# Context attention of a residual stack: one exponential per head from three PSUM banks, and a second bank for the shared uses

## The chip, the cores and the metric

The kernel runs on one core of a Trainium2 chip. Its time is device time in microseconds (us) of one execution. The kernel before was run three times: median 2140.26 us, lowest 2139.30, highest 2146.31. Smaller is better.

## The reference, cut to what matters

A stack of eight sublayers works on x of 4 batches x 512 tokens x 256 features. The change touches the two context attentions (`L0_xcond` and `L1_xcond`, 16 heads of 16 features each, with the same context for both):

```python
q = split_heads(layernorm(x) @ Wq.T + bq)
k = split_heads(ctx @ Wk.T + bk)
v = split_heads(ctx @ Wv.T + bv)
scores = einsum('bhqd,bhkd->bhqk', q, k) * tau + delta
p = softmax(scores / sqrt(16), axis=-1)
x = x + merge_heads(einsum('bhqk,bhkd->bhqd', p, v)) @ Wo.T + bo
```

Between the two attentions stands the sublayer `L0_ffn`, whose part here is one more layer normalisation added to x (lift and gain below). Everything after the attentions (a mixture of experts, a causal attention, two more sparse mixtures) is unchanged.

## The kernel before, in words

The function `context_attention_phase` (L1432 to L1918) does both context attentions as one stream of eight jobs, one for each pair of layer and batch. The order of the work is written out by hand: each step is put at a slot number (`order.put`, L1447 to L1488), a job owns 64 slots, steps of neighbouring jobs interleave, and after sorting every engine walks through the same list and does its own part of each step. The engines meet by semaphores only. TensorE (PE) takes its queue strictly in this order, so a wait of one step holds up all that stand behind it.

A job has 64 units, one for each of 16 heads and 4 tiles of 128 tokens. The main steps of a job:

- **max** (64, one a slot; L1590 on PE, L1812 on VectorE, DVE). A bf16 matmul makes the scores of 128 queries against 512 keys for one head in PSUM bank 0 or 1 in turn. VectorE reduces it to the row maximum. The matmul of unit u waits for the reduction of unit u-2.
- **split_max** (L1889 to L1891 on GpSimd, POOL) and **turn** (L1597 on PE, L1747 and a DMA of L1752 on ScalarE, ACT), four a job, one for every four heads: the maxima are turned into rows and laid below the queries, so that the second product already has the maximum subtracted.
- **score** (L1611, 24 slots behind the max). In the kernel before a step has two heads: two bf16 matmuls into two neighbouring banks, 4 and 5 or 6 and 7. ScalarE takes the exponential of both with one instruction of 1024 columns (L1760) into `probs`. The pair s waits on PE for the exponential of the pair s-2.
- **value** (16 a job, L1625). Every four units, four fp32 products of probabilities and values run side by side on four column strips of the array and accumulate in bank 3. Each fp32 product shows as two records, so a value step has eight. After every fourth, ScalarE copies bank 3 out (L1767), and **select** (L1634 on PE, L1820 and L1822 on VectorE) turns it and divides by the sums.
- **back** (L1641, copied by L1772) and **outp** (L1649, added by L1828 on VectorE): the output projection, twice a job each.
- For the next job: **apply** (L1712 on ScalarE, four instructions) and **turn_n** (L1657, copied by L1719); **kmul/kout** (L1672, L1724), **qmul/qout** (L1681, L1731) and **v** (L1689, L1739), each in two halves c = 0 and 1. GpSimd splits q and k into three bf16 parts (L1839 to L1845), and the sync engine's DMAs spread them. For layer 1 there are also **lift** (L1704 on ScalarE) and **gain** (L1899 to L1901 on GpSimd), and a longer root on GpSimd. **fold** (L1664, L1805) and **bias** (L1907) belong to the bias of the output.

The nine kinds turn, select, back, outp, turn_n, fold, v, kout and qout share one PSUM bank, number 2. `take_bank` (L1560 to L1566) makes PE wait until the use just before has been read out:

```python
if used[0]:
    last = shared[used[0] - 1]
    pe.wait_ge(freed[last[0]], upto(*last))
```

Slots of the shared uses, modulo the 64 of a job: turn 2.9, back 5.3, kmul 8 and 9, select 12.3, turn_n 14 and 17, turn 18.9, select 28.3, qmul 31 and 32, turn 34.9, back 37.3, v 39, outp 42.3, select 44.3, outp 48.3, turn 50.9, kmul 52 and 53, qmul 55 and 56, v 58, select 60.3. A value step closes each group of four slots. Of ScalarE's long work, apply stands at slot 62.0, just before the score step of slot 62.1, and lift at 19.0, between the score steps of 18.1 and 20.1, behind the turn of 18.9.

The causal attention later in the kernel (`causal_phase`, L1921) is not changed. It already takes its exponentials one head at a time (L2325) from three banks in turn, with two shared banks.

Of the kernel before, what the change touches and what calls it, by code (L numbers as in the profile page):

```python
# [18 lines left out]
P = 128  # L19
# [1412 lines left out]
def context_attention_phase(nc, m, layers, loaded, x_rows, late, last):  # L1432
# [8 lines left out]
    UNITS, PAIRS_OF = H * NT, H * NT // 2  # L1441
    LAG = HG * NT + 8
    BANK_M, BANK_O, BANK_P = 2, 3, 4
# [4 lines left out]
    for j, (l, b) in enumerate(jobs):  # L1448
        at = UNITS * j
        if l > 0:  # L1450
            for n, slot in enumerate((-133, -131)):
                order.put(at + slot + 0.5, "stat1", j, n)
            order.put(at - 127.5, "root1", j)
            order.put(at - 109, "lift", j)
            order.put(at - 108, "gain", j)
        if b == 0:
            order.put(at - 60, "fold", j)
        for n, slot in enumerate((-84, -81)):
            order.put(at + slot + 0.5, "stat", j, n)
# [12 lines left out]
        for u in range(UNITS):  # L1472
            order.put(at + u, "max", j, u)
        for g in range(NG):
            order.put(at + HG * NT * (g + 1) - 0.9, "split_max", j, g)
            order.put(at + HG * NT * (g + 1) + 2.9, "turn", j, g)
            order.put(at + LAG + 7 + 16 * g + 13.3, "select", j, g)
        for s in range(PAIRS_OF):
            order.put(at + LAG + 2 * s + 0.1, "score", j, s)
        for v in range(NG * NT):  # L1480
            order.put(at + LAG + 7 + 4 * v + 0.2, "value", j, v)
        for c in range(DC):
            order.put(at + LAG + 45 + 32 * c + 0.3, "back", j, c)
            order.put(at + (106, 112)[c] + 0.3, "outp", j, c)
# [8 lines left out]
            ("qf", [P, S], F32), ("kf", [P, S], F32), ("qp", [P, 3, S], BF16), ("kp", [P, 3, S], BF16), ("probs", [P, 4, 2, S], F32), ("ot", [P, 2, S], F32),  # L1493
# [8 lines left out]
    with Stage(nc, "ctxat", sems, bufs) as (block, k):  # L1502
# [3 lines left out]
        bank = m.ps[:, BANK_M, :]  # L1506
        KROWS, QROWS = 16 * (len(PAIRS) + 1), 16 * len(PAIRS)

# [3 lines left out]
        def last_score(j, c):  # L1512
            return upto("score", j, PAIRS_OF // DC * (c + 1) - 1)
# [43 lines left out]
        def _(pe):  # L1557
            used = [0]

            def take_bank(*use):  # L1560

                assert shared[used[0]] == use
                if used[0]:
                    last = shared[used[0] - 1]
                    pe.wait_ge(freed[last[0]], upto(*last))
                used[0] += 1  # L1566
# [8 lines left out]
            for kind, j, n in STEPS:  # L1575
# [17 lines left out]
                elif kind == "turn":  # L1593
                    pe.wait_ge(k["maxdone"], upto("split_max", j, n))
                    take_bank(kind, j, n)
                    for t in range(NT):
                        ins = nc.tensor.matmul(bank[0:2 * HG, t * P:(t + 1) * P],  # L1597
                                               k["mp"][:, t].rearrange("p a j -> p (a j)"), m.ident_b[:],
                                               start=True, stop=True)
                    ins.then_inc(k["turned"], 1)  # L1600
                elif kind == "score":
                    g, t, i = n // 8, n // 2 % NT, n % 2 * 2
                    if n % 8 == 0:
                        pe.wait_ge(k["mrow"], 16 * upto("turn", j, g))
                    u = order.number[(kind, j, n)]
                    if u >= 2:
                        pe.wait_ge(k["exped"], u - 1)
                    for a in range(2):
                        h = g * HG + i + a
                        c = h // HALF  # L1610
                        ins = nc.tensor.matmul(m.ps[:, BANK_P + 2 * (u % 2) + a, :],  # L1611
                                               k["ks"][0:ROWS, half(j, c), h % HALF, t * P:(t + 1) * P],
                                               k["qs"][0:ROWS, half(j, c), h % HALF, :], start=True, stop=True)
                    ins.then_inc(k["scored2"], 1)
                elif kind == "value":
# [4 lines left out]
                    pe.wait_ge(k["exped"], upto("score", j, 2 * n + 1))  # L1620
# [3 lines left out]
                    for i in range(HG):  # L1624
                        ins = nc.tensor.matmul(m.ps[HP * i:HP * (i + 1), BANK_O, :],  # L1625
                                               k["v"][:, j % 2, t, g * HG + i, :],
                                               k["probs"][:, (2 * u + i // 2) % 4, i % 2, :],
                                               start=(t == 0), stop=(t == NT - 1))
                    ins.then_inc(k["valued"], 1)
                elif kind == "select":  # L1630
                    pe.wait_ge(k["o_out"], upto(kind, j, n))
                    take_bank(kind, j, n)
                    for t in range(NT):
                        ins = nc.tensor.transpose(bank[:, t * P:(t + 1) * P],  # L1634
                                                  k["ot"][:, n % 2, t * P:(t + 1) * P], m.ident[:])
                    ins.then_inc(k["selected"], 1)
                elif kind == "back":
                    pe.wait_ge(k["divided"], upto("select", j, 2 * n + 1))
                    take_bank(kind, j, n)
                    for t in range(NT):  # L1640
                        ins = nc.tensor.transpose(bank[:, t * P:(t + 1) * P], m.y[:, t, n * P:(n + 1) * P],  # L1641
                                                  m.ident[:])
                    ins.then_inc(k["backed"], 1)
                elif kind == "outp":
                    pe.wait_ge(k["back_out"], upto("back", j, DC - 1))
                    take_bank(kind, j, n)
                    for t in range(2):
                        for c in range(DC):
                            ins = nc.tensor.matmul(bank[:, t * D:(t + 1) * D],  # L1649
                                                   k["on"][:, c, (2 * n + t) * P:(2 * n + t + 1) * P], w.o[:, c, :],  # L1650
                                                   start=(c == 0), stop=(c == DC - 1))
                    ins.then_inc(k["outed"], 1)
                elif kind == "turn_n":
                    pe.wait_ge(k["applied"], upto("apply", j))
                    take_bank(kind, j, n)
                    for t in range(NT):
                        ins = nc.tensor.transpose(bank[:, t * P:(t + 1) * P], m.n[:, t, n * P:(n + 1) * P],  # L1657
                                                  m.ident[:])
                    ins.then_inc(k["turned_n"], 1)
                elif kind == "fold":  # L1660
                    need_weights(l)
                    take_bank(kind, j, n)
                    for c in range(DC):
                        ins = nc.tensor.matmul(bank[:, 0:D], w.bvc[:, c:c + 1].to_broadcast([P, P]), w.o[:, c, :],  # L1664
                                               start=(c == 0), stop=(c == DC - 1))
                    ins.then_inc(k["folded"], 1)
                elif kind == "kmul":
# [4 lines left out]
                    ins = nc.tensor.matmul(bank, w.k[:, i, c * P:(c + 1) * P], m.ct[:, b, i, :], start=(i == 0),  # L1672
# [3 lines left out]
                elif kind == "qmul":  # L1676
# [4 lines left out]
                    ins = nc.tensor.matmul(bank, w.q[:, i, c * P:(c + 1) * P], m.nt[:, i, PAD:PAD + S],  # L1681
# [3 lines left out]
                elif kind == "v":  # L1685
                    take_bank(kind, j, n)
                    for t in range(2):
                        for c in range(DC):
                            ins = nc.tensor.matmul(bank[:, t * D:(t + 1) * D],  # L1689
# [5 lines left out]
        def _(act):  # L1695
            for kind, j, n in STEPS:
# [18 lines left out]
                elif kind == "turn_n":  # L1715
# [3 lines left out]
                    nc.scalar.activation(m.nt[:, n, PAD:PAD + S], bank, ACT.Copy).then_inc(k["nt_out"], 1)  # L1719
                elif kind == "kout":  # L1720
# [3 lines left out]
                    nc.scalar.activation(k["kf"][:], bank, ACT.Identity, bias=w.bk[:, n:n + 1])\  # L1724
                        .then_inc(k["kout"], 1)
                elif kind == "qout":
# [4 lines left out]
                    nc.scalar.activation(k["qf"][:], bank, ACT.Identity, bias=k["bqs"][:, l, b, n:n + 1],  # L1731
                                         scale=k["tq"][:, b:b + 1]).then_inc(k["qout"], 1)
                elif kind == "v":
# [3 lines left out]
                    elif j == 0:  # L1737
                        act.wait_ge(k["vset"], 1)
                    nc.scalar.activation(k["v"][:, j % 2, 2 * n:2 * n + 2, :, 0:DK],  # L1739
                                         bank.rearrange("p (t h i) -> p t h i", t=2, h=H), ACT.Copy)\  # L1740
                        .then_inc(k["vout"], 1)
                elif kind == "turn":
# [4 lines left out]
                    nc.scalar.activation(k["mt"][:, u % 2, :], bank[0:2 * HG, :], ACT.Copy).then_inc(k["turn_out"], 1)  # L1747
# [6 lines left out]
                elif kind == "score":  # L1754
                    u = order.number[(kind, j, n)]
                    act.wait_ge(k["scored2"], u + 1)
                    if u >= 4:
                        act.wait_ge(k["valued"], u // 2 - 1)
                    at = BANK_P + 2 * (u % 2)
                    nc.scalar.activation(k["probs"][:, u % 4, :, :], m.ps[:, at:at + 2, :], ACT.Exp)\  # L1760
# [7 lines left out]
                elif kind == "back":  # L1768
                    act.wait_ge(k["backed"], upto(kind, j, n))
                    if j:  # L1770
                        act.wait_ge(k["outed"], upto("outp", j - 1, DC - 1))
                    nc.scalar.activation(k["on"][:, n, :], bank, ACT.Copy).then_inc(k["back_out"], 1)  # L1772
# [3 lines left out]
        def _(dve):  # L1776
# [4 lines left out]
            for kind, j, n in STEPS:  # L1781
# [18 lines left out]
                elif kind == "fold":  # L1800
# [4 lines left out]
                    v.tensor_tensor(k["bo"][:, l, :], bank[:, 0:D], layers[l].bo[:], ALU.add).then_inc(k["fold_out"], 1)  # L1805
# [9 lines left out]
                elif kind == "select":  # L1815
                    dve.wait_ge(k["selected"], upto(kind, j, n))
                    if j and n == 0:
                        dve.wait_ge(k["backed"], upto("back", j - 1, DC - 1))
                    rows = bank.rearrange("p (t j i) -> p t j i", t=NT, j=HG)
# [4 lines left out]
                elif kind == "outp":  # L1824
# [3 lines left out]
                    v.tensor_tensor(x, x, bank.rearrange("p (t d) -> p t d", t=2), ALU.add).then_inc(k["added"], 1)  # L1828
# [974 lines left out]
```

## Time and profile before

| | us |
|---|---|
| median of three runs | 2140.26 |
| lowest, highest | 2139.30, 2146.31 |
| the profiled execution | 2145.86 |
| its span in the profile | 2144.3 |
| PE busy, of the span | 1617.1 (75%) |
| DVE busy | 925.9 (43%) |
| ACT busy | 732.4 (34%) |
| POOL busy | 672.1 (31%) |

The context attention stream takes up the part of the span from about 45 us to 677 us. PE is the TensorE's matmul row, PEld its weight loads. A row of the timeline has the start, the time from the first start to the last end of the merged instructions, the engine, the line, the operation with output and inputs, how many were merged (x2), and in brackets how long the engine had been idle and which instruction's end released it. Matmuls are pipelined: two of 0.38 us that start 0.22 us apart show as one row of 0.60 us. A group of the lines' view has the summed busy time, the mean of one in ns, then the idle time before them with the releasers.

### The profile page before, as it was taken

What the parts mean: (1) busy time and instruction counts of PE and PEld (TensorE: products, weight loads), DVE (VectorE), ACT (ScalarE), POOL (GpSimd) and SP (SyncE); (2) the same over time, 40 slices, a digit from 0 to 9 for tenths busy, and PEclk for the clock granted to TensorE, in tenths of its full rate; (3) what the DMA queues carried; (4) which work ended last, traced back from release to release, by engine and by line L of the source; (5) the groups of instructions that cost most, each with busy time, mean ns of one, the idle gap of its engine ahead of it and who ended that gap; (6) DMA issues with size and microseconds to landing.
All of it is one profiled execution on the core that took longest, in us unless ns stands there. A gap on an engine that the chain in (4) does not pass through costs nothing. (4 is left out here: it accounts for less than half of the span.)

```text
span 2144.3 us, 25843 instructions
## 1 busy us (share of the span) xinstructions
PE 1617.1 (75%) x8296; PEld 992.3 (46%) x8296; DVE 925.9 (43%) x2500; ACT 732.4 (34%) x1298; POOL 672.1 (31%) x1150
## 2 busy tenths in 40 slices
PE   5798988989996879368789861999999322337993
PEld 3333333333333556244444441888888322235772
DVE  3466666666674644325566751101111456530011
ACT  2365665665564124124545540222222000001210
POOL 3533554463200634435243213221220122205102
PEclk9899999999998889578899985999999655558997
DMA  5633123132403435153242202565564010105432
GB/s 165 90 49 61 31 43 49 31 55 37 61 2 117 59 89 129 50 59 60 41 70 31 41 21 79 187 201 178 189 200 150 25 30 30 30 10 167 148 111 86
DMA packets 155045, 174.78 MB, mean 82 GB/s; under 512 B 30632, under 2 KB 138717, under 8 KB 154913
## 3 DMA queue, kind: packets, MB, share of 16 engines
q1 hardware_dynamic: 138113, 145.13, 28.6%
q0 software_dynamic: 14208, 25.53, 4.7%
q10 hardware_dynamic: 2592, 2.49, 0.4%
q8 instruction: 68, 1.11, 0.2%
q14 instruction: 64, 0.52, 0.1%
HBM read 111.00 MB, written 23.36 MB: 63 GB/s over the span
## 5 line engine op out<-in xcount | busy, mean ns | idle before, releaser
L1812 DVE TENSOR_REDUCE ctxat_mx<-banks 128x1 f32<-128x512 f32 x512 | 334.0, 687 | 190.1 <-PE banks L1590 189.5
L1760 ACT ACTIVATE ctxat_probs<-banks 128x1024 f32<-128x1024 f32 x256 | 261.0, 1023 | 177.1 <-PE banks L1611 172.2
L1061 ACT ACTIVATE mx_hidden<-banks,mx_b 128x256 f32<-128x256 f32 (+1 forms) x248 | 120.9, 487 | 444.5 <-PE banks L1036 444.5
L1048 PE MATMUL banks<-mx_w,mx_hidden 128*128 128x256 f32 (+1 forms) x1120 | 251.2, 382 | 4.0 <-ACT mx_hidden L1061 1.2
L1036 PE MATMUL banks<-mx_xt,mx_w 128*128 128x256 f32 (+1 forms) x992 | 236.9, 397 | 9.0 <-DMA mx_b<-in_m_b 9.0
L1048 PEld LDWEIGHTS banks<-mx_w,mx_hidden 128*128 128x128 f32 (+1 forms) x1120 | 202.8, 184 | 46.2 <-ACT mx_hidden L1061 10.2
L1036 PEld LDWEIGHTS banks<-mx_xt,mx_w 128*128 128x128 f32 x992 | 189.8, 192 | 51.3 <-issue 13.4
L1590 PE MATMUL banks<-ctxat_ks,ctxat_qs 99*128 99x512 bf16 x512 | 190.1, 390 | 29.9 <-DVE ctxat_mx L1812 25.5
L2413 DVE TENSOR_REDUCE causal_mx<-banks 128x1 f32<-128x128 f32 (+3 forms) x256 | 119.4, 487 | 116.3 <-PE banks L2175 113.4
L1611 PE MATMUL banks<-ctxat_qs,ctxat_ks 101*128 101x512 bf16 x512 | 154.9, 384 | 3.2 <-DMA ctxat_qs<-ctxat_mt 2.6
L969 POOL DMA_INDIRECT mx_xg<-tokens,mx_ids x70 | 68.7, 981 | 270.7 <-PE banks L1022 217.4
L1590 PEld LDWEIGHTS banks<-ctxat_ks,ctxat_qs 99*128 99x128 bf16 x512 | 49.4, 97 | 202.8 <-DVE ctxat_mx L1812 146.2
L2325 ACT ACTIVATE causal_probs<-banks 128x512 f32<-128x512 f32 (+3 forms) x256 | 105.2, 437 | 109.5 <-PE banks L2198 99.3
L1625 PE MATMUL banks<-ctxat_probs,ctxat_v 128*32 128x512 f32 x1024 | 137.3, 608 | 0.4 <-ACT ctxat_probs L1760 0.4
L1070 DVE COPY mx_xt<-banks 128x512 f32<-128x512 f32 (+1 forms) x31 | 22.5, 726 | 263.4 <-PE banks L1022 263.4
L1081 DVE TENSOR_TENSOR mx_res<-banks,mx_b 128x256 f32<-128x256 f32 (+1 forms) x70 | 29.7, 424 | 232.0 <-PE banks L1048 232.0
L125 PE MATMUL banks<-ident,n 128*128 128x128 f32 x64 | 15.7, 427 | 142.7 <-DVE n L116 142.7
L2173 PE MATMUL banks<-causal_ks,causal_qs 96*128 96x128 bf16 (+3 forms) x256 | 85.7, 337 | 32.4 <-DVE causal_mx L2413 29.1
L2196 PE MATMUL banks<-causal_qs,causal_ks 98*128 98x512 bf16 (+3 forms) x256 | 81.8, 324 | 9.9 <-ACT causal_probs L2325 6.8
L125 PEld LDWEIGHTS banks<-ident,n 128*128 128x128 f32 x64 | 12.3, 217 | 145.2 <-DVE n L116 145.0
L1611 PEld LDWEIGHTS banks<-ctxat_qs,ctxat_ks 101*128 101x128 bf16 x512 | 50.0, 99 | 61.2 <-issue 22.5
L1889 POOL TENSOR_SCALAR ctxat_mp<-ctxat_mx 128x16 bf16<-128x16 f32 x32 | 8.2, 255 | 223.4 <-DVE ctxat_mx L1812 223.3
(515 smaller groups left out, 2648.0 us busy)
## 6 DMA issues: line engine op xcount, KB each, us to landing
mx_w<-in_m_w SPq DMA_DIRECT2D x62, 1024.0 KB, 6.9
ctxat_ks<-ctxat_kp SPq DMA_DIRECT2D x96, 128.0 KB
ctxat_qs<-ctxat_qp SPq DMA_DIRECT2D x96, 128.0 KB, 4.6
results<-mx_res SPq DMA_DIRECT2D x62, 128.0 KB, 1.8
causal_ks<-causal_kp SPq DMA_DIRECT2D x48, 128.0 KB, 4.6
causal_qs<-causal_qp SPq DMA_DIRECT2D x48, 128.0 KB, 7.0
results<-expert_res SPq DMA_DIRECT2D x46, 128.0 KB, 2.2
mx_b<-in_m_b SPq DMA_DIRECT2D x31, 128.0 KB, 7.2
```

The lines of the kernel that those rows point to most:

```text
L1036: ins = nc.tensor.matmul(m.ps[:, 2 + n % 4, 0:rows], k["w1"][:, i % 2, c, f * P:(f + 1) * P], k["xt"][:, i % 2, c, :], start=(c == 0), sto ...
L1048: ins = nc.tensor.matmul(m.ps[0:tiles[t], 6 + u % 2, 0:D], k["hidden"][:, i % 2, f, starts[t]:starts[t] + tiles[t]], k["w2"][:, i % 2, f, ...
L1061: nc.scalar.activation(k["hidden"][:, i % 2, f, :], m.ps[:, 2 + n % 4, 0:rows], ACT.Relu, bias=k["b1"][:, i % 2, f:f + 1]).then_inc(k["rel ...
L1590: nc.tensor.matmul(m.ps[:, u % 2, :], k["qs"][0:ROW_MAX, half(j, c), h % HALF, t * P:(t + 1) * P], k["ks"][0:ROW_MAX, half(j, c), h % HALF ...
L1611: ins = nc.tensor.matmul(m.ps[:, BANK_P + 2 * (u % 2) + a, :], k["ks"][0:ROWS, half(j, c), h % HALF, t * P:(t + 1) * P], k["qs"][0:ROWS, h ...
L1625: ins = nc.tensor.matmul(m.ps[HP * i:HP * (i + 1), BANK_O, :], k["v"][:, j % 2, t, g * HG + i, :], k["probs"][:, (2 * u + i // 2) % 4, i % ...
L1760: nc.scalar.activation(k["probs"][:, u % 4, :, :], m.ps[:, at:at + 2, :], ACT.Exp)\
L1812: v.tensor_reduce(k["mx"][:, g % 2, n // HG % NT, n % HG:n % HG + 1], m.ps[:, u % 2, :], AX_X, ALU.max)\
L2173: nc.tensor.matmul(m.ps[:, u % 2, 0:wide], k["qs"][0:AT_MAX, half(j, c), h % HALF, t * P:(t + 1) * P], k["ks"][0:AT_MAX, half(j, c), h % H ...
L2196: nc.tensor.matmul(bank[:, q0:S], k["ks"][0:DEEP, half(j, c), h % HALF, q0:q0 + P], k["qs"][0:DEEP, half(j, c), h % HALF, q0:S], start=Tru ...
L2325: nc.scalar.activation(k["probs"][:, u % SLOTS, q0:S], m.ps[:, BANK_P + u % SCORES, q0:S], ACT.Exp)\
L2413: v.tensor_reduce(k["mx"][:, g % 2, n // HG % NT, n % HG:n % HG + 1], m.ps[:, u % 2, 0:first_width(n)], AX_X, ALU.max).then_inc(k["maxed"], 1)
```

## The change

- A score step has one head. There are 64 a job, at slots 24 + s + 0.1. Each writes one of three banks (3, 4 and 5, in turn), waits on PE for the exponential of step s-3, and has its own exponential of 512 columns. `probs` keeps its size, as eight slots of one head in place of four of two.
- The accumulating bank of the value steps moves from 3 to 2, and the shared uses alternate between banks 6 and 7 in the order of the list. `take_bank` waits for the use before the last one.
- VectorE's select step waits in addition for its own division of the select before.
- All other steps, their slots and their instructions stay.

The core of the diff (the replacements of `bank` by `bank_of(kind, j, n)` are all alike, and one stands for them):

```diff
-    UNITS, PAIRS_OF = H * NT, H * NT // 2
+    UNITS = H * NT
     LAG = HG * NT + 8
-    BANK_M, BANK_O, BANK_P = 2, 3, 4
+    BANK_O, BANK_P, BANK_M = 2, 3, 6
+    SCORES, SLOTS = 3, 8
...
-        for s in range(PAIRS_OF):
-            order.put(at + LAG + 2 * s + 0.1, "score", j, s)
+        for s in range(UNITS):
+            order.put(at + LAG + s + 0.1, "score", j, s)
...
-        bank = m.ps[:, BANK_M, :]
+        place_of = {s: n for n, s in enumerate(shared)}
...
+        def bank_of(*use):
+            return m.ps[:, BANK_M + place_of[use] % 2, :]
...
-            return upto("score", j, PAIRS_OF // DC * (c + 1) - 1)
+            return upto("score", j, UNITS // DC * (c + 1) - 1)
...
-                if used[0]:
-                    last = shared[used[0] - 1]
+                if used[0] >= 2:
+                    last = shared[used[0] - 2]
                     pe.wait_ge(freed[last[0]], upto(*last))
...
-                        ins = nc.tensor.matmul(bank[0:2 * HG, t * P:(t + 1) * P],
+                        ins = nc.tensor.matmul(bank_of(kind, j, n)[0:2 * HG, t * P:(t + 1) * P],
...
-                    g, t, i = n // 8, n // 2 % NT, n % 2 * 2
-                    if n % 8 == 0:
+                    g, t, i = n // (HG * NT), n // HG % NT, n % HG
+                    h = g * HG + i
+                    c = h // HALF
+                    if n % (HG * NT) == 0:
                         pe.wait_ge(k["mrow"], 16 * upto("turn", j, g))
                     u = order.number[(kind, j, n)]
-                    if u >= 2:
-                        pe.wait_ge(k["exped"], u - 1)
-                    for a in range(2):
...
+                    if u >= SCORES:
+                        pe.wait_ge(k["exped"], u - SCORES + 1)
+                    nc.tensor.matmul(m.ps[:, BANK_P + u % SCORES, :],
...
-                    pe.wait_ge(k["exped"], upto("score", j, 2 * n + 1))
+                    pe.wait_ge(k["exped"], upto("score", j, HG * n + HG - 1))
...
-                                               k["probs"][:, (2 * u + i // 2) % 4, i % 2, :],
+                                               k["probs"][:, (HG * u + i) % SLOTS, :],
...
-                    if u >= 4:
-                        act.wait_ge(k["valued"], u // 2 - 1)
-                    at = BANK_P + 2 * (u % 2)
-                    nc.scalar.activation(k["probs"][:, u % 4, :, :], m.ps[:, at:at + 2, :], ACT.Exp)\
+                    if u >= SLOTS:
+                        act.wait_ge(k["valued"], u // HG - 1)
+                    nc.scalar.activation(k["probs"][:, u % SLOTS, :], m.ps[:, BANK_P + u % SCORES, :], ACT.Exp)\
...
                     dve.wait_ge(k["selected"], upto(kind, j, n))
+                    if upto(kind, j, n) > 1:
+                        dve.wait_ge(k["divided"], upto(kind, j, n) - 1)
```

## Rows read from the trace of the kernel before

**Rows 1.** Busy time by engine in one stretch (columns named in the head line)

```profile
core 0: us, PE busy (x) PEld busy (x) DVE busy (x) ACT busy (x) POOL busy (x), PEclk, DMA share, GB/s
...
100.00:600.00 500.00, 451.23 (x2340) 174.73 (x2337) 320.13 (x576) 300.85 (x373) 211.00 (x474) 0.99 0.30 46
```

**Rows 2.** Costliest groups of the page: VectorE's maximum and ScalarE's exponential

```profile
L1812 DVE TENSOR_REDUCE ctxat_mx<-banks 128x1 f32<-128x512 f32 x512 | 334.0, 687 | 190.1 <-PE banks L1590 189.5
L1760 ACT ACTIVATE ctxat_probs<-banks 128x1024 f32<-128x1024 f32 x256 | 261.0, 1023 | 177.1 <-PE banks L1611 172.2
```

**Rows 3.** Waits from 100 to 600 us: total us, times, longest

```profile
PE banks L1590 <- DVE ctxat_mx L1812: 18.9, 32, 1.3
PE banks L1689 <- ACT ctxat_qf L1731: 9.4, 7, 1.3
PE banks L1597 <- ACT ctxat_qf L1731: 7.0, 7, 1.0
PE banks L1597 <- POOL ctxat_mp L1891: 5.7, 4, 3.7
...
PEld banks L1689 <- ACT ctxat_on L1772: 3.0, 6, 0.5
```

**Rows 4.** Timeline around one v step of the second half, PE and ACT

```profile
202.00 0.59 PE L1590 MATMUL banks<-ctxat_ks,ctxat_qs 99*128 99x512 bf16 x2
203.94 0.70 PE L1689 MATMUL banks<-a_wv,ct 128*128 128x256 f32 x2 [1.35 <-ACT ctxat_qf L1731]
...
202.20 1.02 ACT L1760 ACTIVATE ctxat_probs<-banks 128x1024 f32<-128x1024 f32 x1 [2.90 <-PE banks L1611]
203.12 0.77 ACT L1731 ACTIVATE ctxat_qf<-banks,ctxat_bqs,ctxat_tq 128x512 f32<-128x512 f32 x1
```

**Rows 5.** Timeline around one turn behind a qout, PE and ACT

```profile
171.16 0.60 PE L1611 MATMUL banks<-ctxat_qs,ctxat_ks 101*128 101x512 bf16 x2
172.76 0.38 PE L1597 MATMUL banks<-ident_b,ctxat_mp 128*8 128x128 bf16 x4 [1.01 <-ACT ctxat_qf L1731]
...
171.85 0.77 ACT L1731 ACTIVATE ctxat_qf<-banks,ctxat_bqs,ctxat_tq 128x512 f32<-128x512 f32 x1
```

**Rows 6.** Timeline of one group of four slots without other steps, PE and DVE

```profile
232.54 0.39 PE L1590 MATMUL banks<-ctxat_ks,ctxat_qs 99*128 99x512 bf16 x1
232.77 0.60 PE L1611 MATMUL banks<-ctxat_qs,ctxat_ks 101*128 101x512 bf16 x2
233.20 0.91 PE L1590 MATMUL banks<-ctxat_ks,ctxat_qs 99*128 99x512 bf16 x2
...
234.38 0.38 PE L1590 MATMUL banks<-ctxat_ks,ctxat_qs 99*128 99x512 bf16 x1
234.69 1.07 PE L1625 MATMUL banks<-ctxat_probs,ctxat_v 128*32 128x512 f32 x8
235.69 0.39 PE L1590 MATMUL banks<-ctxat_ks,ctxat_qs 99*128 99x512 bf16 x1
...
232.97 2.54 DVE L1812 TENSOR_REDUCE ctxat_mx<-banks 128x1 f32<-128x512 f32 x4 [0.63 <-PE banks L1590]
```

**Rows 7.** Timeline of ScalarE around one lift

```profile
231.33 0.59 ACT L1747 ACTIVATE ctxat_mt<-banks 8x512 bf16<-8x512 f32 x1
...
232.67 2.07 ACT L1704 ACTIVATE n<-xs,ctxat_shift,ctxat_rs 128x256 f32<-128x256 f32 x4 [0.76 <-ACT ctxat_mt L1747]
234.65 1.91 ACT L1760 ACTIVATE ctxat_probs<-banks 128x1024 f32<-128x1024 f32 x2
```

**Rows 8.** Exponentials in a row (causal phase, then here), and causal scores' wait for them

```profile
1149.88 2.15 ACT L2325 ACTIVATE causal_probs<-banks 128x512 f32<-128x512 f32 x4 [0.89 <-PE banks L2198]
...
661.26 3.90 ACT L1760 ACTIVATE ctxat_probs<-banks 128x1024 f32<-128x1024 f32 x4 [0.51 <-PE banks L1611]
...
PEld banks L2196 <- ACT causal_probs L2325: 13.8, 21, 3.7
```

**Rows 9.** Timeline of PE at the start and at the end of the stream

```profile
54.36 1.09 PE L1657 MATMUL banks<-ident,n 128*128 128x128 f32 x4 [0.78 <-ACT nt L1719]
...
674.26 1.97 PE L1649 MATMUL banks<-a_wo,ctxat_on 128*128 128x256 f32 x8 [0.87 <-DVE xs L1828]
```

More of the change, by code:

```diff
@@ L1633, in _ @@
                     for t in range(NT):
-                        ins = nc.tensor.transpose(bank[:, t * P:(t + 1) * P],
+                        ins = nc.tensor.transpose(bank_of(kind, j, n)[:, t * P:(t + 1) * P],
                                                   k["ot"][:, n % 2, t * P:(t + 1) * P], m.ident[:])
@@ L1648, in _ @@
                         for c in range(DC):
-                            ins = nc.tensor.matmul(bank[:, t * D:(t + 1) * D],
+                            ins = nc.tensor.matmul(bank_of(kind, j, n)[:, t * D:(t + 1) * D],
                                                    k["on"][:, c, (2 * n + t) * P:(2 * n + t + 1) * P], w.o[:, c, :],
@@ L1663, in _ @@
                     for c in range(DC):
-                        ins = nc.tensor.matmul(bank[:, 0:D], w.bvc[:, c:c + 1].to_broadcast([P, P]), w.o[:, c, :],
+                        ins = nc.tensor.matmul(bank_of(kind, j, n)[:, 0:D], w.bvc[:, c:c + 1].to_broadcast([P, P]), w.o[:, c, :],
                                                start=(c == 0), stop=(c == DC - 1))
@@ L1671, in _ @@
                         take_bank("kout", j, c)
-                    ins = nc.tensor.matmul(bank, w.k[:, i, c * P:(c + 1) * P], m.ct[:, b, i, :], start=(i == 0),
+                    ins = nc.tensor.matmul(bank_of("kout", j, c), w.k[:, i, c * P:(c + 1) * P], m.ct[:, b, i, :], start=(i == 0),
                                            stop=(i == DC - 1))
@@ L1680, in _ @@
                         take_bank("qout", j, c)
-                    ins = nc.tensor.matmul(bank, w.q[:, i, c * P:(c + 1) * P], m.nt[:, i, PAD:PAD + S],
+                    ins = nc.tensor.matmul(bank_of("qout", j, c), w.q[:, i, c * P:(c + 1) * P], m.nt[:, i, PAD:PAD + S],
                                            start=(i == 0), stop=(i == DC - 1))
@@ L1688, in _ @@
                         for c in range(DC):
-                            ins = nc.tensor.matmul(bank[:, t * D:(t + 1) * D],
+                            ins = nc.tensor.matmul(bank_of(kind, j, n)[:, t * D:(t + 1) * D],
                                                    m.ct[:, b, c, (2 * n + t) * P:(2 * n + t + 1) * P], w.v[:, c, :],
@@ L1723, in _ @@
                         act.wait_ge(k["ksplit"], 3 * (upto("ksplit", j, n) - 1))
-                    nc.scalar.activation(k["kf"][:], bank, ACT.Identity, bias=w.bk[:, n:n + 1])\
+                    nc.scalar.activation(k["kf"][:], bank_of(kind, j, n), ACT.Identity, bias=w.bk[:, n:n + 1])\
                         .then_inc(k["kout"], 1)
@@ L1730, in _ @@
                         act.wait_ge(k["qsplit"], 3 * (upto("qsplit", j, n) - 1))
-                    nc.scalar.activation(k["qf"][:], bank, ACT.Identity, bias=k["bqs"][:, l, b, n:n + 1],
+                    nc.scalar.activation(k["qf"][:], bank_of(kind, j, n), ACT.Identity, bias=k["bqs"][:, l, b, n:n + 1],
                                          scale=k["tq"][:, b:b + 1]).then_inc(k["qout"], 1)
@@ L1804, in _ @@
                     dve.wait_ge(k["folded"], upto(kind, j))
-                    v.tensor_tensor(k["bo"][:, l, :], bank[:, 0:D], layers[l].bo[:], ALU.add).then_inc(k["fold_out"], 1)
+                    v.tensor_tensor(k["bo"][:, l, :], bank_of(kind, j, n)[:, 0:D], layers[l].bo[:], ALU.add).then_inc(k["fold_out"], 1)
                 elif kind == "max":
@@ L1827, in _ @@
                     x = m.xs[:, b, 2 * n:2 * n + 2, :]
-                    v.tensor_tensor(x, x, bank.rearrange("p (t d) -> p t d", t=2), ALU.add).then_inc(k["added"], 1)
+                    v.tensor_tensor(x, x, bank_of(kind, j, n).rearrange("p (t d) -> p t d", t=2), ALU.add).then_inc(k["added"], 1)
         @block.gpsimd
```

25 lines of the change are left out of this document (11 added, 14 removed).

## The prediction, made before any run of the changed kernel

> **What bounds the kernel now.** I read the windows first. From 100 to 600 us TensorE is busy 451 of 500 us, VectorE 320, ScalarE 301, GpSimd 211, at full clock (0.99) [rows 1]. TensorE is the first limit of this stretch, but a soft one: the others are far from full. The groups by line give the partners of the stream: 512 maxima of 687 ns on VectorE and 256 double exponentials of 1023 ns on ScalarE, which stand idle 190 and 177 us, nearly all of it waiting for TensorE's matmuls [rows 2]. So a faster exponential is worth nothing. What counts is where TensorE itself stands still, and the list of its waits tells that: for the maxima, for the read-out of q (L1731) ahead of v (L1689) and ahead of turn (L1597), and for the turned maxima of GpSimd [rows 3]. No line of that list has a score matmul waiting for an exponential. The waits for the read-out of q are waits for a bank and nothing else: neither v nor turn reads q.
>
> The sum is made against the profiled execution, 2145.86 us (span 2144.3). That is 5.6 us above the median of the three runs, 2140.26. I move the median by the same difference.
>
> **The second shared bank: what it removes.** A row is one instance of a pattern that comes once a job.
>
> v behind qout, second half (slot 58). Two maxima start at 202.00 at a pitch of .22, so the next step could start at 202.44. v starts at 203.94, just behind the read-out of q, which itself ran from 203.12 behind an exponential of 1.02 [rows 4]. Lost: 1.50. The list has 7 such waits in 500 us [rows 3], one for each job after the first. With two banks v needs the bank of kout, six slots back, long free. Behind it nobody is late: VectorE has reduced both maxima. 7 x 1.50 = 10.5. The first two records of v start .32 apart rather than .22 (a row of .70 for two of .38 is a pitch of .32), which I take for a weight load laid bare by the wait: 7 x .10 = .7.
>
> turn behind qout, first half (slot 34.9). The scores before it allow 171.60, it starts at 172.76 [rows 5], 1.16 lost, of which I leave .09 as the usual start of a turn. What is late next would be GpSimd's maxima or the reduction of two maxima back; GpSimd split them at slot 31, before it began on q, and the reduction ends just in time. 7 x 1.07 = 7.5.
>
> v behind back, first half (slot 39). The weight load waits .5 each, six times [rows 3]. Part of that lies beside the last matmul. Between 0 and .5 I take .34: 6 x .34 = 2.0.
>
> Start of the stream. Up to the first maxima turn_n, q and v wait one for another through the one bank; a second turn_n stands idle .78 for the copy of the first [rows 9], and the first one waits likewise for kout. But from here GpSimd's queue (split of q, root, two splits, bias, split of k, maxima) runs without a gap until the first turn, so only what brings q earlier counts. q comes 1.1 (the start-to-start loss of that turn_n, whose row of 1.09 holds four of .42 at a pitch of .21) + .5 earlier. 1.6.
>
> End of the stream. The last outp waits .87 for VectorE's addition, 1.1 in starts [rows 9]. With one back step behind a turn (.6): 1.7.
>
> Smaller bank waits of the same kind (qmul behind kout, turn behind the copy of turn_n, back behind fold) I put at 2.5 by their share of the 500 us in idle time under .3 us each. Sum of gains: 10.5 + .7 + 7.5 + 2.0 + 1.6 + 1.7 + 2.5 = **26.5 us**.
>
> What stays: turn behind GpSimd's maxima, 5.7 us in four waits, one of them 3.7 [rows 3]. Those chains hang on GpSimd's queue, so the time that TensorE saves inside them is lost again. I counted nothing there.
>
> **Head by head: the order.** The score steps go from pairs to single ones, and this is not free on TensorE, although its matmuls are the same. A group of four slots without other steps shows it [rows 6]. Maximum at 232.54 (call it 0), pair, maximum, then one that waits: the two at 233.20 take .91 rather than .60, so the fourth matmul waited .30 for the first reduction (232.97 to 233.66). Then pair, maximum at 1.84, value at 2.15, next group at 3.15. After the change the second maximum comes earlier (.44), the third still waits until 1.18, and the fourth, which had a pair before it, now has one score. It would be ready at 1.62, but the second reduction ends at 232.97 + .69 + .62 (the four take 2.54, so .62 each behind the first) = 234.28, that is 1.74, and the matmul starts at 1.80. Behind it there is now one more score (.22) before the value step. Value at 1.80 + .22 + .31 = 2.33, next group at 3.33: **.18 slower**. A group pays this where VectorE sets its last maximum: two of sixteen without other work, three with VectorE's division, one with its addition, and a few in part, some seven. 7 x .18 x 8 jobs = 10 us. Bounds: 0, if other stalls hide it, and 16 x .18 x 8 = 23 us.
>
> **Head by head: ScalarE.** Four single exponentials in a row take 2.15 in the causal phase, which is (2.15 - .59)/3 = .52 each with .59 for one of 512 columns [rows 7, 8]. Double ones take (3.90 - 1.02)/3 = .96 [rows 8]. So 256 pairs cost 256 x (1.04 - .96) = 20 us more on an engine with 177 us idle [rows 2]: nothing while TensorE sets the pace. Only the last 24 heads, behind the last maximum, run at ScalarE's pace: 12 x .08 = 1 us.
>
> The Trainium skill speaks against this part: "Advanced Engine Details and Errata", section The Read-Write Bubble, says that the memory latency shows between instructions of ScalarE and advises large tiles, and reads of several PSUM banks by one instruction. The trace agrees on the size, .08 a pair [rows 8]. By that rule alone, with ScalarE as the limit, the sum would be 20 us worse; by the row of its idle time it is not.
>
> **Head by head: the look-ahead.** The score steps had two pairs of banks and now have three single ones. TensorE can be three heads ahead of ScalarE, not four. Where does ScalarE do something else for long? At a lift: the copy of turn at 231.33, four instructions from 232.67, the next exponential at 234.65 [rows 7]. After the change the exponential of the score of slot 19.1 stands behind both (its pair stood before them). The fourth score after it, in the group of rows 6, waits for its end, 234.65 + .59 + .06 = 235.30, and was otherwise due at about 234.1. 1.2 lost, in the four jobs that have a lift beside them: 5 us. At apply (slot 62.0) the next scores are held back by VectorE anyway, so 0. For all other places the nearest row is the causal phase, which already works with three banks: its score loads waited 13.8 us for exponentials in 256 heads [rows 8], so at most 27.6 us for 512. I take 0 for them, as ScalarE has a slot of about 1.1 us for each exponential of .52 here.
>
> VectorE's added wait, for its own division of the select before, has been met 16 slots earlier: 0, and no DMA is moved.
>
> Sum: -26.5 + 10 + 1 + 5 = **-10.5, about -11 us**. 2145.86 - 11 = 2135 for an execution like the profiled one, 2140.26 - 11 = **2129** for the median.
>
> **The rivals.** A measurement of this kernel tells changes over some 0.3% (6.4 us) from none.
>
> Rival 1, the waits only move (27%): TensorE leaves the bank wait and meets the next one, VectorE's reduction or GpSimd's turn, some us later. For it: 18.9 us of waits for maxima in the same stretch [rows 3]. Against it: at v and turn VectorE had caught up. Half of the large terms, 9 us, would come back: 2138, no measurable change. The Trainium skill's page "TensorE: Matmul & The Clock Gate" (section HAM oscillation) reports that double buffering in PSUM gave no further gain in its kernel; here the bank waits are visible in the list.
>
> Rival 2, score steps wait for exponentials (9%), and the kernel gets slower: one bank less of look-ahead, at every copy or DMA of ScalarE. Price up to 27.6, of which 5 are counted: +22, giving 2151. The page on the read-write bubble above belongs here: it too would make ScalarE late. It decides from 11 us of such waits on (no gain left), and is measurably slower from 17.
>
> Rival 3, the order costs nothing (8%): bank gains whole, no term for the order and the look-ahead: -26, 2114.
>
> Rival 4, the banks do not alternate in effect (2%), the use before last being as late as the last: only the costs stay, +16, 2156. Against it: before v stands kout two uses back, before turn a select six slots back.
>
> The forecast has 54%.
>
> **How the numbers follow.** Low end: rival 3, 2113. High end: forecast 2129 with the order at its bound (+13), 2142, which holds rival 1 too, and 2 more. Range 2113 to 2144. Faster by over 0.3% (below 2133.8): the forecast mostly, rival 3, a little of rival 1: 61%. Within: most of rival 1, a part of the forecast's spread: 29%. Slower: rivals 2 and 4: 10%.
>
> **What would show it.** In the profile after: no wait of L1689's line or of turn for L1731; turn still waiting for GpSimd; the plain group at 3.33 us instead of 3.15; 512 exponentials of about .59; score matmuls waiting about 1.2 four times behind a lift and hardly elsewhere; the stream shorter by 11 us and all behind it unchanged. I am wrong if plain groups keep 3.15, if score waits add up to more than 10 us, or if the waits for maxima grow by more than the banks' waits shrink.

## The result, and the profile after

The changed kernel took 2131.24 us (median of 8 runs, 2124.90 to 2136.41) beside 2142.90 us for the kernel before, run with it. The ratio is 0.9945, with a 95% interval of 0.9927 to 0.9962: 11.8 us faster by the ratio, against a forecast of 11. A second measurement of both gave 0.9923 (0.9906 to 0.9939).

The page's groups and the wait list of the changed kernel (a line as in [rows 2], then TensorE's waits from 100 to 600 us as in [rows 3]):

```profile
L1814 DVE TENSOR_REDUCE ctxat_mx<-banks 128x1 f32<-128x512 f32 x512 | 331.1, 685 | 181.0 <-PE banks L1594 178.3
L1762 ACT ACTIVATE ctxat_probs<-banks 128x512 f32<-128x512 f32 x512 | 287.4, 599 | 176.8 <-PE banks L1614 159.8
```

```profile
PE banks L1594 <- DVE ctxat_mx L1814: 18.2, 32, 1.3
PE banks L1601 <- POOL ctxat_mp L1895: 6.8, 4, 4.3
PE banks L1637 <- ACT ctxat_ot L1769: 5.6, 27, 0.3
PE banks L1614 <- ACT ctxat_probs L1762: 2.9, 3, 1.0
```

Both waits for the read-out of q are gone from the list. In their place stand two smaller ones: select for ScalarE's copy, and three waits of scores for an exponential. The first costs nothing in the groups that I set side by side: select starts .79 us behind the first maximum of its group in both kernels (239.62 against 238.83 before, 236.17 against 235.38 after). The waits for maxima are as before, and turn's longest wait for GpSimd is 4.3 us in place of 3.7. The v step of [rows 4], in the changed kernel (TensorE, then ScalarE):

```profile
198.84 0.38 PE L1594 MATMUL banks<-ctxat_ks,ctxat_qs 99*128 99x512 bf16 x1
199.06 1.89 PE L1692 MATMUL banks<-a_wv,ct 128*128 128x256 f32 x8
...
199.09 0.77 ACT L1734 ACTIVATE ctxat_qf<-banks,ctxat_bqs,ctxat_tq 128x512 f32<-128x512 f32 x1
```

v starts .22 us behind the last maximum, while ScalarE only begins to read q out. The plain group of [rows 6] in the changed kernel:

```profile
232.07 0.39 PE L1594 MATMUL banks<-ctxat_ks,ctxat_qs 99*128 99x512 bf16 x1
...
233.25 0.39 PE L1594 MATMUL banks<-ctxat_ks,ctxat_qs 99*128 99x512 bf16 x1
...
233.85 0.39 PE L1594 MATMUL banks<-ctxat_ks,ctxat_qs 99*128 99x512 bf16 x1
234.07 0.38 PE L1614 MATMUL banks<-ctxat_qs,ctxat_ks 101*128 101x512 bf16 x1
234.38 1.07 PE L1628 MATMUL banks<-ctxat_probs,ctxat_v 128*32 128x512 f32 x8
235.38 0.39 PE L1594 MATMUL banks<-ctxat_ks,ctxat_qs 99*128 99x512 bf16 x1
```

Third and fourth maximum at 1.18 and 1.78 after the first (forecast 1.18 and 1.80), the group is 3.31 us long (forecast 3.33, before 3.15). And behind a lift, as in [rows 7]:

```profile
228.94 0.39 PE L1594 MATMUL banks<-ctxat_ks,ctxat_qs 99*128 99x512 bf16 x1
230.28 0.39 PE L1614 MATMUL banks<-ctxat_qs,ctxat_ks 101*128 101x512 bf16 x1 [0.95 <-ACT ctxat_probs L1762]
...
227.67 2.07 ACT L1707 ACTIVATE n<-xs,ctxat_shift,ctxat_rs 128x256 f32<-128x256 f32 x4 [0.75 <-ACT ctxat_mt L1750]
229.65 2.51 ACT L1762 ACTIVATE ctxat_probs<-banks 128x512 f32<-128x512 f32 x5
```

**Where the time went.** The order of TensorE's 512 maximum matmuls is the same in both kernels, so the start of each can be set against its twin. Every loss and gain of the stream shows as a step in that difference:

| step of the difference, slot | each | times | sum, us | forecast |
|---|---|---|---|---|
| v behind qout, 56 to 60 | -1.60 | 7 | -11.2 | -11.2 |
| turn behind qout, 32 to 36 | -1.06 | 7 | -7.4 | -7.5 |
| v behind back, 36 to 40 | -.31 | 6 | -1.9 | -2.0 |
| small bank waits | -.23 to -.45 | 10 | -2.9 | -2.5 |
| start of the stream, and rest | | 1 | -1.2 | -1.6 |
| single order, VectorE's groups | +.16 to +.22 | some 40 | +7.7 | +10 |
| behind a lift, 20 to 24 | +1.0 | 3 | +3.0 | +5 |
| longer wait of turn for GpSimd, fourth job | +.8 | 1 | +.8 | 0 |
| low TensorE clock at 183.6 us | | 1 | +1.6 | 0 |
| up to the last maximum | | | -11.5 | |
| tail behind it | | | -1.6 | -.7 |
| last addition of the stream | | | -13.1 | |

("Start, and rest" is what is left when the other steps are taken off. It holds .7 us that were lost before the stream began: the same instruction of ScalarE ahead of it, L1218, starts at 37.70 after and 37.02 before.) The whole spans differ by -12.6, so behind the stream .5 was lost again.

### The profile page after: what moved, and what is told of

Its sections match the earlier page's. It is cut to its first block and busy times, and to the rows that moved or that the text cites. A ratio compares the mean times of both kernels' runs of the same rounds, so it can differ in the third digit from the quotient of the medians.

```text
span 2131.7 us, 26375 instructions
## 1 busy us (share of the span) xinstructions
PE 1621.3 (76%) x8296; PEld 990.8 (46%) x8296; DVE 922.3 (43%) x2500; ACT 751.6 (35%) x1554; POOL 670.5 (31%) x1150
## 5 line engine op out<-in xcount | busy, mean ns | idle before, releaser
L1762 ACT ACTIVATE ctxat_probs<-banks 128x512 f32<-128x512 f32 x512 | 287.4, 599 | 176.8 <-PE banks L1614 159.8
L1594 PE MATMUL banks<-ctxat_ks,ctxat_qs 99*128 99x512 bf16 x512 | 200.6, 393 | 30.9 <-DVE ctxat_mx L1814 24.0
L1036 PEld LDWEIGHTS banks<-mx_xt,mx_w 128*128 128x128 f32 x992 | 190.8, 193 | 51.6 <-issue 13.1
L1614 PE MATMUL banks<-ctxat_qs,ctxat_ks 101*128 101x512 bf16 x512 | 196.2, 386 | 6.6 <-ACT ctxat_probs L1762 3.8
L125 PEld LDWEIGHTS banks<-ident,n 128*128 128x128 f32 x64 | 12.3, 217 | 145.1 <-DVE n L116 144.8
```

What stands on the lines that cost most here:

```text
L1036: ins = nc.tensor.matmul(m.ps[:, 2 + n % 4, 0:rows], k["w1"][:, i % 2, c, f * P:(f + 1) * P], k["xt"][:, i % 2, c, :], start=(c == 0), sto ...
L1594: nc.tensor.matmul(m.ps[:, u % 2, :], k["qs"][0:ROW_MAX, half(j, c), h % HALF, t * P:(t + 1) * P], k["ks"][0:ROW_MAX, half(j, c), h % HALF ...
L1614: nc.tensor.matmul(m.ps[:, BANK_P + u % SCORES, :], k["ks"][0:ROWS, half(j, c), h % HALF, t * P:(t + 1) * P], k["qs"][0:ROWS, half(j, c), ...
L1762: nc.scalar.activation(k["probs"][:, u % SLOTS, :], m.ps[:, BANK_P + u % SCORES, :], ACT.Exp)\
```

## The experiments

The ten variants are called e1 to e10. Each was compared with the kernel before on one chip; "ratio" is its time over that of the kernel before, with the 95% interval. The chips differed: the kernel before took 2153 us beside e1 to e4, 2145 beside the changed kernel's repetition, e5, e7 and e8, 2162 beside e6, e9 and e10. So between variants I compare those of one chip, or the end of the stream's last addition in the trace ("stream to"): 677.0 us before, 663.8 after, 663.6 in the repetition, although the whole time differed by 3 us. Between different kernels this mark also holds what the clock did in the first job and ahead of it, up to 2 us that the edit did not aim at. Where that matters I name the steps of the difference at the edited places. A difference between two "stream to" comes from one trace each.

**e1: one bank for the shared uses.**

```diff
-            return m.ps[:, BANK_M + place_of[use] % 2, :]
+            return m.ps[:, BANK_M, :]
...
-                if used[0] >= 2:
-                    last = shared[used[0] - 2]
+                if used[0]:
+                    last = shared[used[0] - 1]
```

> Single exponentials from three banks, but the shared uses keep one bank (one bank stays unused). Theory A (the gain is the second shared bank; the head-by-head order and the shorter look-ahead cost about 16 us of it): slower than the kernel before by 10 to 16 us, since only the shorter block ahead of the read-out of q (about .4 us a time) comes back; v waits again for the read-out of q. Theory B (the gain comes from ScalarE's finer grain): as fast as the changed kernel, or at least not slower than before.

Ratio 1.0035 (1.0021 to 1.0049); stream to 684.6 us, 7.6 slower than before and 20.8 slower than the changed kernel. The waits for the read-out of q (L1734) are back, shorter, and a new one for the read-out of k (L1727) stands ahead of q's products (TensorE, 100 to 600 us):

```profile
PE banks L1684 <- ACT ctxat_kf L1727: 4.9, 7, 0.7
PE banks L1692 <- ACT ctxat_qf L1734: 4.9, 7, 0.7
PE banks L1601 <- ACT ctxat_qf L1734: 4.0, 7, 0.6
```

Theory B falls: head by head alone is a loss, and the second bank brings all of the gain. The loss was 7.6 and not 10 to 16. The order and the lifts cost less than I had put, as the table shows. The shorter read-outs of q gave back 7.5 us in all (steps of -.64 at v and -.43 at turn, seven times each), more than the .4 a time that I expected, and the new wait for k, which I had not expected, took 5.0 (+.71, seven times).

**e2: a fourth score bank, one shared.**

```diff
-    BANK_O, BANK_P, BANK_M = 2, 3, 6
-    SCORES, SLOTS = 3, 8
+    BANK_O, BANK_P, BANK_M = 2, 3, 7
+    SCORES, SLOTS = 4, 8
```

> As e1, one shared bank, but the idle bank becomes a fourth score bank, so TensorE may be four heads ahead of ScalarE as before the change. Theory A: the 1.2 us behind each of four lifts go, the rest stays: 4 to 6 us faster than e1. If the three banks cost at many places (rival 2 of the prediction): more than 10 us faster than e1.

Ratio 1.0023 (1.0011 to 1.0034), stream to 683.0: 1.6 us faster than e1, less than either theory. Behind a lift the difference to before steps by .69 instead of 1.17, of which .17 is the group's own. The waits for exponentials from 100 to 600 us (TensorE) shrink to:

```profile
PE banks L1614 <- ACT ctxat_probs L1762: 1.1, 3, 0.4
```

So a fourth bank alone takes away half of that cost. With the single order one of the two exponentials that stood ahead of turn and lift as one pair now stands behind them, and a fourth bank does not bring it forward. But this order is not the other half by itself either: e3, next, brings that exponential forward, keeps three banks, and still waits .95 there. The kernel before, with both pairs and four banks, has no such wait.

**e3: scores in pairs again, three banks kept.**

```diff
-            order.put(at + LAG + s + 0.1, "score", j, s)
+            order.put(at + LAG + s // 2 * 2 + 0.1, "score", j, s)
```

> The changed kernel with one edit: score steps stand in pairs in the written order (slots 24, 24, 26, 26 and so on), as before the change; three banks and single exponentials stay. Theory A: a plain group takes 3.15 us again, and the kernel is about 10 us faster than the changed one (2121). Rival: in a pair the second head waits for an exponential that ScalarE has not finished, plain groups stay at 3.3 or more and nothing is gained.

Ratio .9878 (.9859 to .9896), stream to 655.3, 8.5 less than the changed kernel (forecast about 10). The score behind the first lift, and a plain group (TensorE):

```profile
226.59 0.39 PE L1614 MATMUL banks<-ctxat_qs,ctxat_ks 101*128 101x512 bf16 x1 [0.95 <-ACT ctxat_probs L1762]
...
228.13 0.39 PE L1594 MATMUL banks<-ctxat_ks,ctxat_qs 99*128 99x512 bf16 x1
228.35 0.60 PE L1614 MATMUL banks<-ctxat_qs,ctxat_ks 101*128 101x512 bf16 x2
228.79 0.90 PE L1594 MATMUL banks<-ctxat_ks,ctxat_qs 99*128 99x512 bf16 x2
...
231.27 0.39 PE L1594 MATMUL banks<-ctxat_ks,ctxat_qs 99*128 99x512 bf16 x1
```

3.14 us again. The term of the order is shown, and its sign: it is the pair in the written order, not the pair in one instruction, that was worth something. Its size is about 7 us and not the whole 8.5: 1.6 of these are a fall of TensorE's clock at 183.6 us that the changed kernel has and this one has not (last experiment), and the seven jobs behind the first gained 7.1 without it (the first job's 1.1 and a tail 1.2 longer cancel). Single exponentials from three banks keep up with the pairs but for the lifts: of 3.1 us of score waits from 100 to 600 us, 2.9 stand there.

**e4: lift spread over four slots** (one instruction a slot).

```diff
-            order.put(at - 109, "lift", j)
+            for t, slot in enumerate((-109, -108, -107, -106)):
+                order.put(at + slot, "lift", j, t)
```

> The changed kernel with one edit: the four instructions of lift stand at slots 19, 20, 21 and 22 rather than all at 19. Theory A: the score behind a lift no longer waits 1.2 us, four times: about 4 to 5 us faster than the changed kernel (2127). Rival: the stall there has another cause (GpSimd's turned maxima), nothing changes.

Ratio .9888 (.9868 to .9908), stream to 658.7, 5.1 less than the changed kernel. The steps behind lifts shrink to .19 to .25 with the group's own .17 among them. The score waits for exponentials leave TensorE's list, so the mechanism is as forecast. That the sum is too is in part luck: the places with a lift gave 3.2 us, and 1.8 came up to the end of the first job, beside which no lift stands. The 3.2 are .92 at each of the three lifts that stalled, and .5 in the fourth job, where the clock stayed low for 4.5 us behind the start of turn and not for 6.1. The step of +.8 at the turn of the fourth job stays (.87 here), so it is no cost of the lift.

**e5: three banks for the maxima, one shared.**

```diff
-                    if u >= 2:
-                        pe.wait_ge(k["maxed"], u - 1)
+                    if u >= 3:
+                        pe.wait_ge(k["maxed"], u - 2)
...
-                    nc.tensor.matmul(m.ps[:, u % 2, :], ...
+                    nc.tensor.matmul(m.ps[:, (0, 1, 7)[u % 3], :], ...
```

> As e1 (one shared bank, single exponentials from three banks), but the free bank becomes a third one for the maxima. Theory: the group of four slots is set by the two banks of the maxima. With three, a plain group comes near TensorE's own 2.8 us and the waits for VectorE mostly go: 20 to 35 us faster than e1, so faster than the changed kernel by 0 to 15. Rival: VectorE's own pace (0.65 us each) sets the groups, and less than 10 us come off.

Ratio .9896 (.9880 to .9913) where the changed kernel had .9923 (.9906 to .9939) on the same chip, so by the times alone the two are not told apart; stream to 657.9, 26.6 less than e1 and 5.9 less than the changed kernel. A plain group takes 2.84 us, the maxima at an even .44 (TensorE):

```profile
583.21 0.39 PE L1594 MATMUL banks<-ctxat_ks,ctxat_qs 99*128 99x512 bf16 x1
...
583.65 0.38 PE L1594 MATMUL banks<-ctxat_ks,ctxat_qs 99*128 99x512 bf16 x1
...
584.09 0.38 PE L1594 MATMUL banks<-ctxat_ks,ctxat_qs 99*128 99x512 bf16 x1
...
586.05 0.39 PE L1594 MATMUL banks<-ctxat_ks,ctxat_qs 99*128 99x512 bf16 x1
```

So it was the two banks of the maxima that set these groups. The free bank is worth 27 us to the maxima and 21 to the shared uses.

**e6: early fold alone**, ahead of the bias that waits for it.

```diff
-            order.put(at - 60, "fold", j)
+            order.put(at - (66 if j else 60), "fold", j)
```

> The changed kernel with the fold of the second layer six slots earlier, nothing else. Theory: the 4.3 us for which GpSimd's bias waits for fold go, and with them the stall of about 4 us at the first turn of the fourth job; the low clock of 6.8 us behind it goes too. From e7 (its trace gained 3.8 at that turn and 1.6 behind it against e3): 5 to 6 us faster than the changed kernel. Rival: GpSimd has other work queued and the gain is under 2 us.

Ratio .9897 (.9879 to .9914), stream to 656.6, 7.2 less. GpSimd's wait for fold and TensorE's long one at turn are in the changed kernel (280 to 310 us, GpSimd and TensorE) and not in this one, where 1.0 is left of the latter:

```profile
POOL xs L1911 <- DVE ctxat_bo L1807: 4.3, 1, 4.3
...
PE banks L1601 <- POOL ctxat_mp L1895: 4.3, 1, 4.3
```

The low clock behind that turn (303.0 to 309.8 us in the changed kernel) is gone as well. I had forecast 5 to 6, and 7.2 is not the fold's alone: the steps of the fourth job give 4.9. Another 1.6 is the fall of the clock at 183.6 us, which this kernel does not have, and .8 came up to the end of the first job.

**The combinations.** e7, pairs, split lift and early fold:

> The changed kernel with three edits of the written order: pairs of score steps as in e3, lift spread over four slots as in e4, and fold of the second layer six slots earlier, ahead of the bias that waits for it on GpSimd. From e3 (8.5 us less than the changed kernel in the trace) and e4 (4 us): 12 us. The early fold takes away GpSimd's wait of 4.3 us and with it the stall of 3.9 us at the first turn of the fourth job and the low clock behind it: 4 to 7 us more. Sum: 16 to 19 us faster than the changed kernel. Rival: the stall at that turn has another cause, 12 us only.

Ratio .9851 (.9836 to .9867), stream to 645.2: 18.6 less than the changed kernel, 1.6 of it again the missing fall of the clock at 183.6 us.

e8, third max bank taken from the scores:

```diff
-    SCORES, SLOTS = 3, 8
+    SCORES, SLOTS = 2, 8
...
+                    nc.tensor.matmul(m.ps[:, (0, 1, 5)[u % 3], :], ...
```

> The changed kernel with the third score bank given to the maxima (three for maxima, two for scores, two shared). Theory: waits for maxima go (20 us or more), but TensorE is only two heads ahead of ScalarE, so every copy of ScalarE between two exponentials stops it: I expect these to take back 10 to 20, so between 10 us faster and the same as the changed kernel. If two banks suffice: over 15 us faster.

Ratio .9894 (.9878 to .9910), stream to 656.6, 7.2 less than the changed kernel: in the forecast span. Each lift now costs up to 3.2 us against the kernel before.

e9, three banks for the maxima with split lift and early fold:

> e5 (three banks for maxima, three for scores, one shared) with the split lift and the early fold. If the gains add: e5 is 6 us faster than the changed kernel, lift 4, fold 5.5: 15 us faster than it, like e7. If not: the stalls overlap.

Ratio .9860 (.9843 to .9877), stream to 649.2: 14.6 less than the changed kernel, as forecast. Against e5 the two edits brought 8.7 us, where e4 and e6 together ended 12.3 earlier (5.1 and 7.2). That is no overlap: at their own places they give 8.5 us here (2.9 behind three lifts, 5.6 in the fourth job) and gave 8.1 singly (3.2 and 4.9). What is missing lay in the first job and in the clock at 183.6 us, which the edits did not aim at.

e10, e8 with split lift and early fold:

> e8 (three banks for maxima, two for scores, two shared) with the split lift and the early fold. In e8's trace each lift cost 3.2 us. Spread, most of it goes (10 us), the fold brings 5.5, and e8 itself is 6 us faster than the changed kernel: 18 to 22 us faster than that, the fastest so far. Rival: with two score banks each single instruction of lift still stops TensorE, and less than 15 us are left.

Ratio .9843 (.9829 to .9858), stream to 646.5, 17.3 less than the changed kernel, a little under the forecast of 18 to 22. TensorE's waits there, 100 to 600 us:

```profile
PE banks L1615 <- ACT ctxat_probs L1763: 8.3, 22, 0.7
...
PE banks L1595 <- DVE ctxat_mx L1815: 0.3, 1, 0.3
```

The waits for maxima are gone, those for exponentials have come. e7 and e10 cannot be told apart by their intervals; e7 is .7% faster than the changed kernel on one chip (.9851/.9923 = .993), and e10, on another chip, about as much.

**The changed kernel again.**

> The changed kernel once more, beside the next ones on one chip. Ratio to the kernel before as measured (0.993 to 0.996). Its TensorE clock fell for 3.4 us at 183.6 us in the first profile, which cost 1.8 us there. Theory A: that is chance of one execution and not a part of the change, and the same place shows full clock here. Rival: it falls there again.

The rival holds. The clock fell at the same place. Two stretches of the repetition (columns as in [rows 1]):

```profile
180.00:183.40 3.40, 1.90 (x11) 0.89 (x10) 2.97 (x7) 1.84 (x4) 0.00 (x0) 1.00 0.00 0
183.40:186.80 3.40, 3.40 (x13) 0.86 (x12) 2.23 (x9) 0.60 (x1) 1.76 (x8) 0.50 0.01 2
```

TensorE was busy 1.90 of 3.40 us, waiting for VectorE's division and statistics, then went from 2.4 to 1.2 GHz. The kernel before has the same wait of 1.3 us, once a job, and no fall there; e3, e6 and e7 have none either. e4 has one of 3.4 us elsewhere, at 478.0 us, in the sixth job and behind the same wait (1.3 us). e8 has three, at 228.0, 378.2 and 453.3 us, each just behind a score that had waited 1.7 us at a lift. So the fall comes behind such waits, and at which of them differs from kernel to kernel; in both profiles of the changed kernel it cost 1.6 us. Why it comes at this one of the job-by-job waits and at no other was not tried.

## Why the prediction was right, and which of its terms were off

The bound. TensorE's own waits set the stream, and ScalarE's 26 us of extra work (287.4 against 261.0 busy) did not: e3 has 512 single exponentials too (277.0 busy) and ends its stream 8.5 us earlier. The forecast's 20 us came from starts of instructions in a row, the 26 are busy time. The rule of the Trainium skill ("Advanced Engine Details and Errata", The Read-Write Bubble: large tiles, several banks in one instruction) agrees with the trace on the work, and did not set the time here.

The second bank. The two large terms came out to .1 us. They could, as the waiting steps need nothing from the instruction that they waited for, and VectorE had caught up: the waits did not move on (rival 1), since the waits for maxima are 18.2 beside 18.9 us. The Trainium skill's page "TensorE: Matmul & The Clock Gate" (section HAM oscillation) reports a kernel in which double buffering in PSUM gave no further gain; here a second shared bank gave 21 us (663.8 against 684.6 in e1).

The order. The mechanism was right, in place and size for one group (3.31 against 3.33), and is shown by e3 and e5. The number of groups was too high: I counted seven of sixteen, and four pay in nearly every job (slots 20, 24, 28 and 44), two more in some, and most of the last job's. Those at 60 mostly do not, as VectorE holds the next group's first maximum back anyway. 7.7 us, not 10.

The look-ahead. 3.0, not 5: three lifts cost 1.0 each, as the group behind a lift already paid its .17, and the fourth lift cost nothing, because it lies under the low clock behind the long turn of the fourth job, where no score waits for an exponential. The reason was half right: of the two changes behind it, a fourth bank alone leaves a wait of .4 (e2), pairs alone leave .95 (e3). Rival 2 does not come true anywhere else: TensorE's matmuls stood 2.9 us for exponentials in 500. The price that I gave that rival was read from a row of weight loads, though, and the like row of the changed kernel is larger:

```profile
PEld banks L1614 <- ACT ctxat_probs L1762: 9.8, 27, 1.3
```

These waits mostly cost nothing: the steps of the difference show no loss by them outside the lifts.

Turn behind GpSimd. I put it at nothing, since what is saved inside these chains is lost again. At the first turn of the fourth job more than that was lost: the wait grew from 3.7 to 4.3 us and the group by .8.

The start shows 1.2 in place of 1.6, with all that is left over, and .7 of loss ahead of the stream in it, so this term cannot be checked to the tenth. GpSimd's queue did get a gap of .3 us; the clock was low from 70.9 to 77.8 us, where the kernel before had full clock, which I take for the reason. The end gave 1.6 and not .7: the clock was low at the last outp of the kernel before (from 670.3 us) and not at that of the changed one.

What I left out: the clock at 183.6. The errors (-2.3 for the order, -2.0 for the lifts, +.8 for turn, +1.6 for the clock, +.4 for the start, -.4 for the small waits, -.9 for the tail) partly cancel. That the sum came out so close is in part luck: it is better than its parts, and the measured gain has an interval of 8 to 16 us itself.

Rival 3 (order free) and rival 4 (banks not alternating) are excluded by the group of 3.31 us and by e1.

## What to carry to other kernels

When a queue waits for a buffer whose last user it does not read, a second buffer can pay the whole wait, as it did here, where the engines behind it had caught up at that moment: read both from the timeline before costing it. When many small steps alternate in one queue, their order has a price of its own: ask for each bank pair when the step that sets the pace may start, and put other work ahead of that step, not behind it. A freed PSUM bank should be priced for every ring that could have it: here 27 us as a third maximum bank, 21 as a second shared one, 2 as a fourth score bank. And when a variant gains as much as forecast, look where: of the 7.2 us of the early fold 4.9 were its own.

## What the runs showed of the hardware

The stream repeats to some hundredths of a us: steps of -1.60 seven times, to .01. TensorE's clock did so too: its fall at 183.6 us came in both profiles of the changed kernel (183.4 in the second), and a fall of 3.4 us cost 1.6 us. A stall of 3.7 us behind a busy stretch was followed by a low clock (0.50) of 6.8 us in the kernel before, and one of 3.8 us by 3.4 us of it in e1, e2 and e5. In e6 the stall of 4.3 us shrank to 1.0 and the low clock went with it: the fourth job became 4.9 us shorter, where the wait was 3.3 us shorter and a wait of 1.0 for an exponential behind the lift came back. So by subtraction the low clock of 6.8 us had cost some 2.5 us (an estimate).
